# A depthwise 7x7 convolution on another partition layout: 16 frequencies by 8 rows, three products per channel

## What was changed

The partitions of `field` become 16 frequencies by 8 rows. The free dimensions are batch, channel, 4 strips of frequencies, and 33 columns to a strip (32 and one of padding); a slot has 132 columns where it had 130. A channel then takes three products: two row shifts with all 128 partitions, and a third over 96 partitions of a halo tile, which holds the three neighbouring frequencies on either side, for both shifts. The halo is copied from `field` to `halo` within SBUF by DMA, eight copies for four channels of a pair, once these are normalised. SyncE issues all of the copies, between the tap loads. The taps come as one load of 128 x 384 per channel instead of two of 64 x 548.

Around it: the small weight loads are issued by GpSimd, and the input loads of batches 2 and 3 by ScalarE. The channel sum of batch 2 on TensorE comes after the first eight channels of the convolution instead of ahead of them. The squares of `x` are taken in pieces of 8 channels instead of 16. The sums of the first pair's convolved values are taken later, beside the second pair. The tile of the scan's states is addressed as 8 rows by 32 columns instead of 2 by 128, and the stores to `t_dram` have runs of 1 KB instead of 128 B.

```diff
-SLOT = ROWS2 + 2
+R_IN, F_IN = 8, 16
+R_OUT, F_OUT = T // R_IN, F // F_IN
+STRIP = R_OUT + 1
+SLOT = F_OUT * STRIP
-ROW_SHIFTS = 4
-TAP_WIDTH = (ROW_SHIFTS - 1) * TAP_STEP + P
+HALO_F = K // 2
+HALO = 2 * 2 * HALO_F * R_IN
+HALO_RUN = (F_OUT - 1) * STRIP - 1
+TAP_COLS = 3 * P
 TAP_RING = 4
+CONV_TURN = 2 * TAP_RING
...
+        def halo_copy(eng, side, shift, m, b, i, k):
+
+            source = (F_IN - HALO_F) * R_IN if side == 0 else 0
+            to = (2 * side + shift) * HALO_F * R_IN
+            to_at, at = (STRIP, shift) if side == 0 else (0, STRIP + shift)
+            return eng.dma_start(halo[to:to + HALO_F * R_IN, k, b, :, to_at:to_at + HALO_RUN],
+                                 inner[source:source + HALO_F * R_IN, 2 * m + b, bass.ds(i, TAP_RING), at:at + HALO_RUN])
...
             def load_taps(k, c, slot):
                 if past(k, TAP_RING):
                     sp.wait_ge(conv_done, k - TAP_RING + 1)
-                for e in range(2):
-                    sp.dma_start(tap_ring[e * F:(e + 1) * F, slot, :], tap_windows[c, e]).then_inc(taps_in[slot], 16)
+                sp.dma_start(tap_ring[:, slot, :], taps[c]).then_inc(taps_in[slot], 16)
...
+            def load_halo(m, i, k):
+
+                first = i + m * C
+                sp.wait_ge(normed1, first + TAP_RING)
+                if past(first, CONV_TURN):
+                    sp.wait_ge(conv_done, first - TAP_RING)
+                for side in range(2):
+                    for shift in range(2):
+                        for b in range(2):
+                            halo_copy(sp, side, shift, m, b, i, k).then_inc(halo_in[k], 16)
...
+            with rolled(sp, CONV_TURN, C - CONV_TURN, CONV_TURN) as i:
+                turn(0, i)
+                load_halo(0, i + TAP_RING, 1)
+                turn(0, i + TAP_RING)
+                load_halo(0, i + CONV_TURN, 0)
...
-            def conv(m, i, first):
+            def conv(m, i, group, first=False):
                 pe.wait_ge(normed1, i + (m * C + TAP_RING))
+                pe.wait_ge(halo_in[group], (i + m * C) // CONV_TURN * 128 + 128)
                 for j in range(TAP_RING):
                     c = i + j
                     k = i + (m * C + j)
-                    pe.wait_ge(taps_in[j], (k // TAP_RING) * 32 + 32)
+                    pe.wait_ge(taps_in[j], (k // TAP_RING) * 16 + 16)
                     if not first:
                         pe.wait_ge(conv_kept, k - CONV_RING + 1)
-                    for s in range(ROW_SHIFTS):
-                        last = pe.matmul(conv_out[j], tap_ring[:, j, s * TAP_STEP:s * TAP_STEP + P], shifted(s)[:, 2 * m:2 * m + 2, c, 0:ROWS2],
-                                         start=(s == 0), stop=(s == ROW_SHIFTS - 1))
-                    last.then_inc(conv_done, 1)
+                    for shift in range(2):
+                        pe.matmul(conv_out[j], tap_ring[:, j, shift * P:(shift + 1) * P],
+                                  strips[:, 2 * m:2 * m + 2, c, :, shift:shift + R_OUT], start=(shift == 0), stop=False)
+                    pe.matmul(conv_out[j], tap_ring[0:HALO, j, 2 * P:3 * P], halo_strips[:, group, :, j, :, 0:R_OUT],
+                              start=False, stop=True).then_inc(conv_done, 1)
```

More of the change, by code:

```diff
@@ L39 @@
 HALF = C // 2
-SQUARES = C // 4
+LOAD = C // 4
+LOADS = C // LOAD
+SQUARES = 8
 PIECES = C // SQUARES
+EARLY_SQUARES = 20
 CHUNK = 8
@@ L107, in build @@
         r_dram = nc.dram_tensor("r_dram", [4, 2 * BT, P], F32).ap()
[L108 to L119, removed]
+        field = sb("field", [P, B * REGION])
+        inner = field[:].rearrange("p (b c q) -> p b c q", b=B, c=C)
+        strips = field[:].rearrange("p (b c f q) -> p b c f q", b=B, c=C, f=F_OUT)
         sums_at = 31 * BLOCK
@@ L222, in build @@
         pre = [bank_h[s // 2][:, (s % 2) * 512:(s % 2) * 512 + ROWS_COLS] for s in range(len(CHAINS))]
-        x_first_in = [sem(f"x_first_in{k}") for k in range(PIECES)]
+        x_first_in = [sem(f"x_first_in{k}") for k in range(LOADS)]
+        halo_zeroed = sem("halo_zeroed")
+        halo_in = [sem(f"halo_in{k}") for k in range(2)]
         x_in = [sem(f"x_in{k}") for k in range(2 * B)]
@@ L312, in main_steps, with add_states @@
         def main_steps(eng, body):
[L313 to L320, removed]
-        def square_at(n):
[L324 to L334, removed]
+            for strip in range(STRIPS):
+                for m, s in CHAINS:
+                    body(m, s, strip, 0)
+                with rolled(eng, 1, F_IN, MAIN_STEP) as i:
+                    for k in range(MAIN_STEP):
+                        for m, s in CHAINS:
+                            body(m, s, strip, i + k)
+        def square_at(n):
+            if n < EARLY_SQUARES and n % 4 >= 2:
+                return early_square[:, n % 4 - 2]
+            return square1[:, n % 2]
+        steps_of = field[:].rearrange("p (x f q) -> p f x q", f=F_IN, q=SLOT)
+        def add_states(eng, tile, strip, f):
+            at = tile.rearrange("p (s x q) -> p x s q", s=STREAMS, q=R_OUT)
+            by_strip = steps_of[:, f, :, 0:ROWS2].rearrange("p x (s l q) -> p l x s q", s=STREAMS, l=STRIPS)
+            return eng.tensor_tensor(at, at, by_strip[:, strip], ALU.add)
         def collect(n, k):
@@ L343, in by_row, with load_x @@
             return ap.rearrange("p (x t) -> p x t", t=BT)
+        def load_x(eng, b, start, channels, done):
+            at = start * SLOT
+            eng.dma_start(field[:, b * REGION + at:b * REGION + at + channels * SLOT],
+                          xa[b, :, at:at + channels * SLOT]).then_inc(done, 16)
+        def halo_copy(eng, side, shift, m, b, i, k):
[4 more added lines that the diff above has]
+                                 inner[source:source + HALO_F * R_IN, 2 * m + b, bass.ds(i, TAP_RING), at:at + HALO_RUN])
         block = ctx.enter_context(nc.Block())
@@ L348, in _ @@
         def _(sp):
[L349 to L355, removed]
+            for piece in range(LOADS):
+                load_x(sp, 0, piece * LOAD, LOAD, x_first_in[piece])
             for h in range(2):
-                load_x(1, h * HALF, HALF, x_in[2 + h])
+                load_x(sp, 1, h * HALF, HALF, x_in[2 + h])
             def load_taps(k, c, slot):
@@ L375, in _ @@
[L375 to L389, removed]
-                for k in range(TAP_RING):
[L391 to L394, removed]
+            sp.wait_ge(halo_zeroed, 1)
+            def load_halo(m, i, k):
[7 more added lines that the diff above has]
+                            halo_copy(sp, side, shift, m, b, i, k).then_inc(halo_in[k], 16)
@@ new lines, in turn @@
+            def turn(m, i):
+                for k in range(TAP_RING):
+                    load_taps(i + (m * C + k), i + k, k)
+            load_halo(0, 0, 0)
+            load_halo(0, TAP_RING, 1)
+            turn(0, TAP_RING)
+            load_halo(0, CONV_TURN, 0)
+            with rolled(sp, CONV_TURN, C - CONV_TURN, CONV_TURN) as i:
[3 more added lines that the diff above has]
+                load_halo(0, i + CONV_TURN, 0)
@@ L396, in _ @@
+            turn(0, C - CONV_TURN)
+            load_halo(0, C - TAP_RING, 1)
+            turn(0, C - TAP_RING)
+            load_halo(1, 0, 0)
+            with rolled(sp, 0, C - CONV_TURN, CONV_TURN) as i:
+                turn(1, i)
+                load_halo(1, i + TAP_RING, 1)
+                turn(1, i + TAP_RING)
+                load_halo(1, i + CONV_TURN, 0)
+            turn(1, C - CONV_TURN)
+            load_halo(1, C - TAP_RING, 1)
+            turn(1, C - TAP_RING)
             sp.wait_ge(square_summed, 4 * B)
@@ L398, in store_piece @@
             def store_piece(n, half, piece):
-                m, t2 = block_cols(n)
                 if piece == 0:
                     sp.wait_ge(t_collected, n + C_BLOCKS)
[L403 to L407, removed]
+                k_at = half * F_IN + 2 * piece
@@ L409, in blocks @@
+                at = 2 * R_IN * piece
+                sp.dma_start(t_dram[k_at:k_at + 2, :, bass.ds(chain_col(n), ROWS_COLS)].rearrange("k p q -> p k q"),
+                             collected[:, half, at:at + 2 * R_IN, :].rearrange("p (k x) q -> p k (x q)", k=2)
+                             ).then_inc(t_stored[half], 16)
             def blocks(u, k):
@@ L475, in load_again @@
                     reused(sp, re_norm, n, 1)
[L476 to L481, removed]
+                    for r in range(R_IN):
+                        sp.dma_start(again[:, 0, :].rearrange("p (f r t) -> p r f t", r=R_IN, t=BT)[:, r],
+                                     t_dram[bass.ds(n // C_BLOCKS % STRIPS * F_IN, F_IN), :,
+                                            bass.ds(chain_col(n) + n % C_BLOCKS * BT + r * R_OUT, BT)].rearrange(
+                                                "k p q -> p k q")).then_inc(re_in, 16)
                 load_again(0)
@@ L533, in _ @@
             pool.wait_ge(consts, 2)
```

(158 more changed lines are left out.)

254 lines of the change are left out of this document (132 added, 122 removed).

## The computation

```python
x = x + conv_block(_ln_c(x), ...)       # _ln_c: normalised over the 64 channels
# conv_block: depthwise 7x7 convolution over (T, F), bias,
#   layer norm over channels, 64 -> 256 linear, gelu, 256 -> 64 linear, scale, residual
t = _to_tokens(x)                       # (4, T*F, 64)
t = t + ffn(_ln_t(t), ...)
# ffn: linear, batch norm over all tokens, then a scan over the tokens:
#   y = sigmoid(wx_t + y @ V.T)
x = _from_tokens(t, x)
```

## Baseline

| | |
|---|---|
| median of 3 runs | 766.0 us (765.45 to 769.89) |
| the profiled execution | 768.99 us |
| its span in the trace | 767.2 us |
| TensorE busy | 721.9 us, 94% |
| VectorE busy | 617.2 us, 80% |
| ScalarE busy | 494.7 us, 64% |
| GpSimd busy | 175.4 us, 23% |
| moved by DMA | 136.85 MB in 188218 packets, 146320 of them under 512 B |

### One profiled run, no edit

How to read it: one execution, slowest core, us unless ns; L and a number is a source line. 1 busy time by engine, 2 the same in 40 slices (tenths; PEclk the granted TensorE clock), 3 DMA queues, 4 the chain that set the end, 5 groups by cost and what they waited for, 6 DMA issues and landing times.

```text
span 767.2 us, 14529 instructions
## 1 busy us (share of the span) xinstructions
PE 721.9 (94%) x3339; PEld 443.1 (58%) x3339; DVE 617.2 (80%) x1062; ACT 494.7 (64%) x835; POOL 175.4 (23%) x107
## 2 busy tenths in 40 slices
PE   6789999989999989999999989999999998699995
PEld 6688888878888854444444434444344443356553
DVE  5875899999982467888888868888788787698887
ACT  5416666344444468777777757777677775387885
POOL 0000000000000002232232222322232325108995
PEclk9989999999999999999999999999999999599999
DMA  9795665645666622366566555656565666865997
GB/s 378 257 379 153 160 165 152 163 125 162 162 165 162 162 66 69 98 145 137 135 146 139 135 121 133 142 138 137 121 153 130 144 141 135 203 281 204 415 419 304
DMA packets 188218, 136.85 MB, mean 178 GB/s; under 512 B 146320, under 2 KB 146448, under 8 KB 186896
## 3 DMA queue, kind: packets, MB, share of 16 engines
q1 hardware_dynamic: 188176, 136.41, 62.9%
HBM read 102.57 MB, written 33.80 MB: 178 GB/s over the span
## 4 chain that ended last, share of the span: by engine, by line
PE 75%; DVE 14%; SPq 4%; issue 4%; DMA 2%; ACT 1%; DVEq 0%; ACTq 0%
PE bank_h L1206 17%; PE bank_h L1247 15%; PE bank_o L1279 15%; PE bank_h L1330 10%; PE bank_w L1272 8%; DVE arena L758 8%; PE bank_y L1237 4%; PE bank_t L1229 3%; SPq L374 2%; PE bank_w L1175 1%; DVE field L820 1%; DVE bank_h L1098 1%; DMA field<-in_xa 1%; DVE field L821 1%; SPq L363 1%
## 5 line engine op out<-in xcount | busy, mean ns | idle before, releaser
L541 POOL TENSOR_TENSOR arena<-t_var,half 128x8 f32<-128x8 f32 x64 | 105.6, 1650 | 543.9 <-DVE t_var L963 543.9
L1206 PE MATMUL bank_h<-field,arena 128*128 (+1 forms) x1024 | 222.5, 378 | 4.9 <-ACT arena L604 3.7
L1206 PEld LDWEIGHTS bank_h<-field,arena 128*128 128x128 f32 x1024 | 192.2, 188 | 34.3 <-issue 6.1
L658 ACT ACTIVATE arena<-bank_h,b_all 128x1024 f32<-128x1024 f32 x128 | 136.4, 1132 | 0.0
L601 ACT ACTIVATE field<-bank_h,dwb 128x256 f32 (+1 forms) x128 | 61.1, 477 | 110.4 <-PE bank_h L1206 108.0
L1247 PE MATMUL bank_h<-y_t,w_c 64*128 64x512 f32 x512 | 127.4, 616 | 0.8 <-ACT arena L658 0.8
L1279 PE MATMUL bank_o<-arena,w_s 128*64 128x512 f32 x512 | 124.0, 605 | 0.0
L758 DVE TENSOR_TENSOR arena<-arena 128x1024 f32<-128x1024 f32 (+5 forms) x95 | 86.7, 912 | 10.1 <-ACT arena L587 8.2
L1098 DVE SCALAR_TENSOR_TENSOR bank_h<-field,bn,bank_h 128x256 f32<-128x256 f32 (+1 forms) x188 | 77.3, 459 | 13.2 <-PE bank_h L1330 10.9
L1279 PEld LDWEIGHTS bank_o<-arena,w_s 128*64 128x64 f32 x512 | 31.1, 136 | 84.4 <-issue 84.4
L1024 DVE SCALAR_TENSOR_TENSOR arena<-bank_o,cols,arena 128x512 f32<-128x512 f32 x64 | 48.0, 750 | 37.4 <-PE bank_o L1279 36.3
(11 more groups left out here) (120 smaller groups left out, 765.0 us busy)
## 6 DMA issues: line engine op xcount, KB each, us to landing
arena<-in_taps SPq DMA_DIRECT2D x256, 137.0 KB, 2.9
arena<-in_x_blocks SPq DMA_DIRECT2D x64, 256.0 KB, 2.7
t_dram<-arena SPq DMA_DIRECT2D x64, 256.0 KB, 3.7
arena<-t_dram SPq DMA_DIRECT2D x32, 512.0 KB, 6.2
out<-arena SPq DMA_DIRECT2D x32, 512.0 KB, 7.1
arena<-r_dram SPq DMA_DIRECT2D x120, 128.0 KB, 2.9
field<-in_xa SPq DMA_DIRECT2D x6, 2080.0 KB, 15.9
field<-in_xa SPq DMA_DIRECT2D x4, 1040.0 KB, 8.0
```

What stands on the lines that cost most here:

```text
L541: pool.tensor_tensor(r, t_var[:, (k - 5) % 4, :].rearrange("p (t g) -> p t g", g=2), half[:].rearrange("p (t g) -> p t g", g=2), ALU.pow). ...
L658: nc.scalar.activation(hidden[:, kk % 2, q, :], bank_h[q][:], ACT.Gelu_apprx_tanh, bias=b1_all[:, q:q + 1]).then_inc(gelu_done, 1)
L1206: last = pe.matmul(conv_out[j], tap_ring[:, j, s * TAP_STEP:s * TAP_STEP + P], shifted(s)[:, 2 * m:2 * m + 2, c, 0:ROWS2], start=(s == 0), ...
```

## Forecast, written ahead of the run

The prediction took SyncE's queue to bound the convolution stage once TensorE's products shrank. From 766 us it took 14 us for the stage and 8 us at the start, giving 744 us, with a range of 720 to 772 us.

## On the chip

Run time went up by 13.7%.

The kernel became slower: 871.9 us in the median (870.37 to 873.09, 4 runs) against 765.7 us for the kernel before, a ratio of 1.137 with a 95% interval of 1.132 to 1.141. The forecast was 744 us, faster.

A forecast was written before the change was run, and what follows sets the result against it.

The forecast's parts named there:

- the stage before is TensorE's: Convolution stage, about 57 to 278 us of the trace before: TensorE is the bound, working 217 of 221 us.
- three products cost 1.30 us per channel: Convolution stage: three products instead of four take 1.30 us per channel, not 1.73; 128 channels would give back 55 us.
- SyncE is the next bound: Convolution stage: twelve issues at 0.54 us make 6.5 us per four channels, 32 turns 207 us, 14 us less than before.
- The rival that the forecast named: Convolution stage: 0.65 us halo copies and late taps make 8 us turns, kernel about 793 us; slower by over 1%: 0.14.
- VectorE holds the stage at about 180 us: Convolution stage: VectorE has 175 us of work, hardly any removed, so the stage can't go below about 180 us.
- 8 us are gained at the start: Convolution start: waits of 9.4 and 5.3 us shrink, the first halo copy adds about 3 us; 8 us taken as gained.
- The channel sum of the third batch: Convolution start: products waited 9.4 us for this sum before; it now comes after eight channels.
- one landing, 3 us: Convolution start: the first halo copy adds about 3 us.
- the 5.3 us behind large loads: Convolution start: products waited 5.3 us for taps behind large loads, which are now on another queue.
- later stages stay as they were: After the convolution: products and vector work are kept; runs of 32 elements and 1 KB stores count as nothing.

## Looking back

### Why the prediction was wrong

The main cause of the slowdown is SyncE's queue. It issues eight halo copies and four tap loads for every four channels, one behind the other, and a halo copy holds it for 0.95 us, from one to the next. That makes a turn of 10.0 us where TensorE has its four channels done in 7.0 us, and in 5.2 us at the full clock. The 32 turns take 320 us, where the stage took 221 us before (both from 57 us on). With one copy in eight the kernel took 767.0 us, and with the same eight copies shared between SyncE and GpSimd 774.8 us, against 871.9 us. The Trainium skill, page Perfetto Trace Analysis, section What "DMA-bound" means, names this case: the issuing engine's track is solid with DMA slices, and these are the generation of descriptors, not the moving of data. The trace agrees: the issues and the short steps between them fill 9.7 of the 10.0 us of a turn, and the DMA engines are at 39% in the stage. Where that section goes on that large descriptors are what matters, the measurement differs: runs of 1976 bytes in place of 392 took the issue only from 0.80 to 0.74 us.

Point by point:

- That the stage before is TensorE's, and that three products cost 1.30 us per channel: right. In the changed kernel's undisturbed channels a channel takes 1.30 us (four records in 0.86 us and two in 0.44, one channel behind another), by the starts of these rows:

```profile
150.99 1.03 PE L1285 MATMUL bank_h<-field,arena 128*128 x4
...
151.85 0.60 PE L1287 MATMUL bank_h<-arena 96*128 96x256 f32 x2
...
152.29 1.03 PE L1285 MATMUL bank_h<-field,arena 128*128 x4
```

- That SyncE is the next bound, with twelve issues per four channels: right as a mechanism, and this is the step that failed by its size. The forecast priced a halo copy like a tap load, 0.54 us, and came to 6.5 us per turn. A copy took 0.95 us from one to the next. The tap loads it had nearly right: 0.51 us, since one load of 128 rows is issued in 0.33 us where the 64-row loads took 0.47. Eight copies at 0.95 and four loads at 0.51 are 9.7 us, and with the gaps between them 10.0 us were measured. The missed size is 3.5 us a turn, 3.3 us of it the copies, and 112 us over 32 turns. The rival that the forecast named had the right mechanism, taps that come late behind the copies, but with 0.65 us a copy it was still too small by a third: it gave 793 us.
- That a copy would be so dear could be seen in no row of the kernel before, where nothing copied from SBUF to SBUF and nothing moved 24 rows. But its trace did show that the price of an issue on SyncE depends on the transfer: 0.29 us for a store to `r_dram`, 0.47 us for a tap load, 0.59 us for a load from `r_dram` that is repeated over 64 rows. The forecast took one price for all. The runs show what the cost is not: a quarter of the bytes and runs per copy brought 65 ns. They show a part of what it hangs on: copies of 32 rows on partitions 0, 32, 64 and 96, in place of 24 rows on 0, 24, 48 and 72, brought 0.19 us. The cause of that part, and the rest, stay open.
- That VectorE holds the stage at about 180 us once SyncE doesn't: right about the engine, wrong about the length. With one copy in eight, leaving out 17 us of VectorE's sums took the kernel from 767.0 to 750.6 us. But the forecast took the busy time as if it could be packed; with one copy in eight, 181 us of work took 214 us, as VectorE waits for ScalarE's squares (22 us in that run) and ScalarE for VectorE (20 us). So even with one copy in eight the kernel took 767.0 us, against 769.9 us for the kernel before beside it.
- That 8 us are gained at the start: wrong. The first product of the convolution began at 48.40 us before and at 57.07 us in the changed kernel, 8.7 us later. The channel sum of the third batch did move behind the first eight channels, but it was not all that the start waited for. The first channels were normalised by VectorE at 41.4 us before and only at 47.9 us now; why they came later was not separated. The rows are the last step of this, the kernel before and then the changed one:

```profile
40.17 1.23 DVE L821 TENSOR_TENSOR field<-field,arena 128x1032 f32<-128x1032 f32 x1
```

```profile
46.68 1.26 DVE L883 TENSOR_TENSOR field<-field,arena 128x1056 f32<-128x1056 f32 x1
```

Then the first copy was issued at 48.02 us, the issue of the eighth ended at 54.61, and it landed at 56.8. The forecast counted one landing, 3 us, where eight issues stand before it; with one copy the first product began at 51.60 us. And the 5.3 us behind large loads were hardly a wait: TensorE was at work on the first four channels for most of them and idle for 1.25 us.
- That later stages stay as they were: wrong by 5.5 us, which lie at the very end. From the mark to VectorE's two last adds both kernels took 481 us; what follows took 7.6 us before and 12.9 us now. GpSimd adds the states to the output tiles, and the states now lie in rows of 32 elements. The rows are those of all these adds, the kernel before and then the changed one (ns as min/median/max):

```profile
L334 POOL TENSOR_TENSOR arena<-arena,field x30: 1985/2175/2371, 693.3 to 755.8; 128x1024 f32<-128x1024 f32 x30
L334 DVE TENSOR_TENSOR arena<-arena,field x2: 1220/1222/1225, 759.6 to 760.7; 128x1024 f32<-128x1024 f32 x2
```

```profile
L350 POOL TENSOR_TENSOR arena<-arena,field x30: 2356/2369/2398, 792.7 to 859.9; 128x1024 f32<-128x1024 f32 x30
L350 DVE TENSOR_TENSOR arena<-arena,field x2: 1212/3046/4880, 858.4 to 863.2; 128x1024 f32<-128x1024 f32 x2
```

An add of GpSimd went from 2.17 to 2.37 us; that the shorter rows are the reason is likely and was not tested. Before, GpSimd was done at 758.1 us and VectorE's two adds began at 759.6 us. Now GpSimd is still at work when they begin, and the first of them took 4.88 us in place of 1.22. These are 3.7 us; the rest lies between VectorE's last work and the end and was not separated.

The missed size of the turns, the 8 us at the start and these 5.5 us make 125.5 of the 128 us between the forecast and the measurement.

### What to carry to other kernels

Count the transfers that an in-order queue must issue in one turn of the loop, and price each kind by a row of its own kind; a copy within SBUF, or one of another number of rows, is not priced by a load. Where no row of that kind exists, the spread of the other rows belongs in the range. Where a queue is full, its share of the chain and its back-to-back issues show it, while no engine and not the DMA engines look full; fewer copies or a second queue then help (105 and 97 us here), smaller ones hardly do (17 us). And when one bound is lifted, the next engine's busy time is a floor and not the length that it will take.

### What the runs showed of the hardware

- The issue of a DMA on SyncE took 0.33 us (128 rows of 1536 bytes from DRAM), 0.61 us (32 rows of 4 x 392 bytes within SBUF), 0.74 us (24 rows, one run each, of 392 or 1976 bytes) and 0.80 us (24 rows of 4 x 392 bytes). For the copies of 24 rows it went neither with the bytes (9 or 47 KB) nor, to speak of, with the number of runs (24 or 96). GpSimd issued the last kind in 0.58 us.
- A copy of 24 rows issued by SyncE left 13 events on its semaphore, one of 32 rows 16, a store of 8 rows 9; the same 24-row copies issued by GpSimd left 16.
- VectorE's add of two SBUF operands took 4.88 us in place of 1.22 when GpSimd's adds on SBUF were running, and ended 1.1 us after the last of them. The Trainium skill, page SBUF — State Buffer, section SBUF: two separate sides, says that such a pair shares ports by an exclusive lock, which the one that starts first holds for its whole instruction while the other blocks. The trace agrees that VectorE's add was held back; but it was held back, too, by a GpSimd add that started 1.4 us after it.
- The granted clock of TensorE was 1.00 (2.4 GHz) in the stage before and 0.84 in the stage after, where it paused in every turn. The first four records behind a pause of 3.26 us took 2.07 us, and 1.03 us once they ran on. The windows of these two stretches show a granted clock of 0.50 (1.2 GHz) and of 1.00, the number behind TensorE's, VectorE's, ScalarE's and GpSimd's busy times:

```profile
157.00:159.40 2.40, 2.39 (x6) 1.93 (x7) 2.37 (x2) 0.00 (x0) 0.00 (x0) 0.50 0.59 192
161.00:164.00 3.00, 3.00 (x14) 2.29 (x13) 2.97 (x3) 1.68 (x4) 0.00 (x0) 1.00 0.17 38
```

SyncE's queue waited for TensorE for only 2.5 us in the whole stage, so the lower clock cost little here.
